# Picking deg instead of dis for gathered rows, and a rearranged start of a GNN and mixture-of-experts kernel

**Profile.** One profiled execution on the slowest core, in us unless ns is written; L12 is line 12 of the kernel. 1 busy time (PEld: TensorE's weight loads), 2 busy tenths in 40 slices (PEclk: granted clock), 3 DMA queues, 4 the chain that ended last, 5 costly groups with the idle time before them and its releaser, 6 DMA issues.

```text
span 673.0 us, 14693 instructions
## 1 busy us (share of the span) xinstructions
PE 633.6 (94%) x3677; PEld 546.9 (81%) x3677; DVE 529.4 (79%) x1657; ACT 350.9 (52%) x723; POOL 433.5 (64%) x1138
## 2 busy tenths in 40 slices
PE   2756999999999999999999999999999999999996
PEld 2534888888888888888888888888888888888884
DVE  7989688888788877888877887788778877887764
ACT  1336566655565555665455555555555545554531
POOL 5456778878788887887755555555555555555552
PEclk9979899999999999999999999999999999999999
DMA  7430444554444455454433342233333433331011
GB/s 177 132 110 16 143 132 158 161 170 148 141 141 141 144 174 167 155 164 162 145 94 95 111 123 94 94 115 117 97 94 109 119 100 94 109 113 61 33 47 51
DMA packets 45867, 79.94 MB, mean 119 GB/s; under 512 B 11190, under 2 KB 11319, under 8 KB 45842
## 3 DMA queue, kind: packets, MB, share of 16 engines
q1 hardware_dynamic: 44082, 73.90, 34.9%
q0 software_dynamic: 1760, 5.77, 2.7%
HBM read 48.34 MB, written 31.31 MB: 118 GB/s over the span
## 4 chain that ended last, share of the span: by engine, by line
PE 85%; DVE 7%; POOL 3%; ACT 2%; issue 2%; DMA 0%; SPq 0%; ACTq 0%; POOLq 0%; DVEq 0%
PE bank L974 68%; PE bank L999 6%; PE bank L968 5%; PE bank L959 2%; PE bank L1016 2%; DVE both L1152 1%; PE bank L1017 1%; DVE both L1167 1%; DVE st L1194 1%; DVE hot_own L1234 1%; POOL rstd L558 1%; DMA cst<-constants_dram 0%; DVE g_stats L1207 0%; DVE hL L1321 0%; POOL g_rstd L536 0%
## 5 line engine op out<-in xcount | busy, mean ns | idle before, releaser
L974 PE MATMUL bank<-wH,split 128*128 128x512 f32 x632 | 212.5, 397 | 0.0
L974 PE MATMUL bank<-w1H,split 128*128 128x296 f32 x632 | 142.0, 299 | 0.3 <-DVE split L1316 0.3
L974 PEld LDWEIGHTS bank<-wH,split 128*128 128x128 f32 x632 | 119.8, 190 | 25.5
L807 ACT ACTIVATE w_nat<-both,shift,scale 128x512 f32<-128x512 f32 x79 | 64.5, 816 | 135.0 <-POOL shift L568 135.0
L974 PE MATMUL bank<-wL,split 128*128 128x512 f32 x316 | 125.7, 398 | 0.0
L974 PEld LDWEIGHTS bank<-w1H,split 128*128 128x128 f32 x632 | 106.6, 188 | 5.1 <-issue 0.9
L800 ACT ACTIVATE both<-bank,dis 128x512 f32<-128x512 f32 x79 | 54.4, 688 | 107.1 <-PE bank L974 107.1
L618 POOL TENSOR_TENSOR both<-both,xr 128x512 f32<-128x512 f32 x79 | 101.8, 1289 | 1.4
L610 POOL TENSOR_TENSOR pick<-same,gw 128x16 f32<-128x16 f32 x79 | 17.1, 216 | 112.4 <-DVE same L1345 111.0
L974 PE MATMUL bank<-w1L,split 128*128 128x296 f32 x316 | 88.3, 299 | 0.0
L1331 DVE COPY lg<-bank 128x8 f32<-128x8 f32 x79 | 13.2, 167 | 88.8 <-PE bank L974 88.2
(11 more groups left out here) (192 smaller groups left out, 1364.9 us busy)
## 6 DMA issues: line engine op xcount, KB each, us to landing
xr<-in_x_dram SPq DMA_DIRECT2D x78, 256.0 KB, 2.7
out_dram<-both SPq DMA_DIRECT2D x78, 256.0 KB, 2.1
win<-edge_rows SPq DMA_DIRECT2D x73, 258.0 KB, 2.8
edge_rows<-staged SPq DMA_DIRECT2D x18, 516.0 KB, 2.7
w_nat<-in_L_gnn_W_dram SPq DMA_DIRECT2D x1, 1024.0 KB, 7.4
edge_rows<-first_rows SPq DMA_DIRECT2D x2, 512.0 KB, 5.2
w_nat<-in_L_ffn_W_dram SPq DMA_DIRECT2D x4, 128.0 KB
w_nat<-in_L_ffn_W_dram SPq DMA_DIRECT2D x1, 512.0 KB
```

The lines of the kernel that those rows point to most:

```text
L807: nc.scalar.activation(z1[:, q, :], x1[:, t.c % RING, :], ACT.Identity, bias=shift[:, 1, q:q + 1], scale=scale[:, 1, q:q + 1]).then_inc(s_ ...
L974: last = mm(out, l, r, start=(i == 0), stop=(i == len(groups) - 1))
```

**Old kernel.**

| | before |
|---|---|
| median of 3 runs | 674.96 us |
| profiled execution: its time, its span | 674.82 us, 673.0 us |
| busy: PE, DVE, ACT, POOL | 633.6, 529.4, 350.9, 433.5 us |
| chain that ended last, share by engine | PE 85%, DVE 7%, POOL 3%, ACT 2%, issue 2% |
| W load (1024 KB), issue to landing | 7.4 us |
| PE busy, 0 to 20, 20 to 40, 40 to 60, 60 to 70 us | 6.69, 14.75, 14.83, 3.73 us |
| PE busy, 300 to 400 us | 99.90 us |

**Task.**

```python
x: (10000, 512); src, dst: 12500 edges, sorted by dst, a self loop for each node among them
# layer 1
n1 = layernorm(x)
row = concat(src, arange(N)); col = concat(dst, arange(N))
deg = segment_sum(ones, row)
dis = rsqrt(deg)
h = n1 @ W.T + b
x = x + relu(segment_sum((dis[row] * dis[col])[:, None] * h[row], col))
# layer 2: 8 experts of 32 hidden units, the best 2 for each row, and a shared one
n2 = layernorm(x)
weights, selected = top_k(n2 @ Wg + bg, 2); weights = softmax(weights)
comb = weights spread over the 8 experts, 0 for those not selected
y[e] = relu(n2 @ W1[e] + b1[e]) @ W2[e] + b2[e]
x = x + sum_e comb[e] * y[e] + 0.5 * (relu(n2 @ Ws1 + bs1) @ Ws2 + bs2)
```

**Change tried.** For each gathered row the kernel picks the integer deg (two bf16 parts) instead of dis (three), and GpSimd takes both roots, deg^-0.5 and (deg * var)^-0.5, by one power (edge_scales). W1 is shifted by its means on TensorE, by products with the identity, between the chunks; its high part is cast by ScalarE and its low part made by GpSimd, where before GpSimd shifted it, ScalarE cast the high part and VectorE made the low part. The one-hots of the first six tiles (own_onehot) move from VectorE to GpSimd. The constants are loaded earlier, W and the bias column behind W1. The wait for the row starts (s_rows) stands one step later, and in the first steps Wmm precedes T1. The diff, cut:

```diff
...
+PREPARE_AT = {0: 2, 1: 3, 3: 4, 5: 5}
+GATHER_AT = {0: 3, 1: 4, 3: 5, 4: 6}
...
+            sp.dma_start(cst[:], consts).then_inc(s_const, 16)
+            sp.dma_start(src_i[:], src.rearrange("(p j) -> p j", p=EP)).then_inc(s_src, 16)
             sp.wait_ge(s_next, 1)
             sp.dma_start(next_i[0:EP - 1, :], dst[1:1 + (EP - 1) * EJ].rearrange("(p j) -> p j", j=EJ)).then_inc(s_nexti, 16)
             sp.dma_start(next_i[EP - 1:EP, 0:EJ - 1], dst[1 + (EP - 1) * EJ:E].rearrange("(p j) -> p j", p=1)).then_inc(s_nexti, 16)
-            sp.dma_start(cst[:], consts).then_inc(s_const, 16)
-            sp.dma_start(src_i[:], src.rearrange("(p j) -> p j", p=EP)).then_inc(s_src, 16)
-            sp.dma_start(w_nat[:], W.rearrange("(o p) i -> p o i", p=P)).then_inc(s_wts, 16)
-
...
-            sp.dma_start(b_col[:], b.rearrange("(o p) -> p o", p=P), allow_slow_non_contiguous=True).then_inc(s_bcol, 16)
-            for t in range(2):
-                load_x(Tile(None, t))
             for c in range(DC):
...
             sp.dma_start(bias1[:, LOGIT:F1], bg.rearrange("(a k) -> a k", a=1)).then_inc(s_small, 16)
-            for t in range(2, 4):
-                load_x(Tile(None, t))
+            sp.dma_start(w_nat[:], W.rearrange("(o p) i -> p o i", p=P)).then_inc(s_wts, 16)
...
+            sp.dma_start(b_col[:], b.rearrange("(o p) -> p o", p=P), allow_slow_non_contiguous=True).then_inc(s_bcol, 16)
+            load_x(Tile(None, 0))
...
-            def edge_rsqrt(k, n=1):
+            def edge_scales(k, n=1):
 
                 j = slice(k.slot, k.slot + n)
-                pool.wait_ge(s_gmv, k.number(n))
-                nc.gpsimd.tensor_tensor(g_var[:, j], g_mv[:, j, 1:2].rearrange("p k a -> p (k a)"), eps[:].to_broadcast([P, n]),
-                                        ALU.add).then_inc(s_gvar, n)
-                pool.wait_ge(s_gvar, k.number(n))
-                nc.gpsimd.tensor_tensor(g_rstd[:, j], g_var[:, j], half[:, 0:n], ALU.pow).then_inc(s_grstd, n)
-
-            def edge_scale(k, n=1):
-
-                j = slice(k.slot, k.slot + n)
-                weights = dis_g[:, k.c:k.c + n] if k.known() else dis_now[:, j]
+                column = lambda a: a.rearrange("p k a -> p (k a)")
                 if k.known():
                     pool.wait_ge(s_dgot, (k.c + n - 1) // J4 + 1)
-                else:
-                    pool.wait_ge(s_dnow, k.number(1 - LEAD - 1 - RING // 2))
-                pool.wait_ge(s_grstd, k.number(n))
-                nc.gpsimd.tensor_tensor(g_scale[:, j], g_rstd[:, j], weights, ALU.mult).then_inc(s_gsc, n)
-                pool.wait_ge(s_gsc, k.number(n))
-                nc.gpsimd.tensor_tensor(g_mean[:, j], g_mv[:, j, 0:1].rearrange("p k a -> p (k a)"), g_scale[:, j], ALU.mult).then_inc(s_gm, n)
+                    nc.gpsimd.tensor_tensor(column(g_pair[:, j, 0:1]), deg_g[:, k.c:k.c + n], tiny[:, 0:n], ALU.add).then_inc(s_dnow, n)
+                pool.wait_ge(s_gmv, k.number(n))
+                nc.gpsimd.tensor_tensor(g_var[:, j], column(g_mv[:, j, 1:2]), eps[:].to_broadcast([P, n]), ALU.add).then_inc(s_gvar, n)
+                pool.wait_ge(s_dnow, k.number(n))
+                pool.wait_ge(s_gvar, k.number(n))
+                nc.gpsimd.tensor_tensor(column(g_pair[:, j, 1:2]), column(g_pair[:, j, 0:1]), g_var[:, j], ALU.mult).then_inc(s_gw, n)
+                pool.wait_ge(s_gw, k.number(n))
+                nc.gpsimd.tensor_tensor(column(g_roots[:, j, :]), column(g_pair[:, j, :]), half[:, 0:2 * n], ALU.pow).then_inc(s_groot, n)
+                pool.wait_ge(s_groot, k.number(n))
+                nc.gpsimd.tensor_tensor(g_mean[:, j], column(g_mv[:, j, 0:1]), column(g_roots[:, j, 1:2]), ALU.mult).then_inc(s_gm, n)
                 pool.wait_ge(s_gm, k.number(n))
-                nc.gpsimd.tensor_tensor(g_shift[:, j], weights, g_mean[:, j], ALU.subtract).then_inc(s_scaled, n)
+                nc.gpsimd.tensor_tensor(g_shift[:, j], column(g_roots[:, j, 0:1]), g_mean[:, j], ALU.subtract).then_inc(s_scaled, n)
+
+            def own_onehot(t):
+
+                if t.c >= 2:
+                    pool.wait_ge(s_sum, t.c - 1)
+                for k in range(FIRST):
+                    last = nc.gpsimd.tensor_scalar(hot_own[:, t.c % 2, k, :], iota, ckey[:, k:k + 1],
+                                                   cst[:, C_BASE + t.c:C_BASE + t.c + 1], ALU.subtract, ALU.is_equal)
+                last.then_inc(s_own, 1)
...
-            pool.wait_ge(s_bcol, 16)
-            nc.gpsimd.tensor_tensor(b_part[:], b_col[:], mean_w[:, 0:1].to_broadcast([P, DC]), ALU.mult).then_inc(s_bpart, 1)
             pool.wait_ge(s_csrc, 1)
-            for k in range(FIRST):
+            for k in range(FIRST + 1):
                 gather(Rows(None, k))
-            edge_rsqrt(Rows(None, 0), FIRST)
-            pool.wait_ge(s_mv[0], 2)
...
+            pool.wait_ge(s_ckey, 1)
+            for t in range(2):
+                own_onehot(Tile(None, t))
+            edge_scales(Rows(None, 0), FIRST)
+            pool.wait_ge(s_mv[0], 1)
+            norms(Tile(None, -2), 0, slice(0, 1), base[:, 0, 0:1])
...
+            def first_layer(some):
+                for c in some:
+                    pool.wait_ge(s_w1H, c + 1)
+                    nc.gpsimd.tensor_tensor(w1L[:, c, :], w1_nat[:, c, :], w1H[:, c, :].bitcast(F32), ALU.subtract).then_inc(s_w1L, 1)
+
+            def second_layer(c):
+                pool.wait_ge(s_w2H, c + 1)
+                nc.gpsimd.tensor_tensor(w2L[:, c, :], w2_nat[:, c, :], w2H[:, c, :].bitcast(F32), ALU.subtract).then_inc(s_w2L, 1)
...
+            pool.wait_ge(s_first, FIRST)
+            first_layer(range(2))
+            pool.wait_ge(s_mv[0], 2)
+            norms(Tile(None, -1), 0, slice(1, 2), base[:, 1, 0:1])
...
+                    edge_scales(prepared)
+                if s.known() and s.c + 2 < OWN:
+                    own_onehot(s.back(-2))
+                if s.known():
+                    if s.c == 0:
+                        first_layer(range(2, DC))
+                    elif s.c < 3:
+                        second_layer(s.c - 1)
+                    elif s.c == 3:
+                        third_group()
                 if s.known() and s.c == RING - 1:
                     pool.wait_ge(s_dgot, K // J4)
                 if gathered:
...
+            act.wait_ge(s_bcol, 16)
+            nc.scalar.activation(b_part[:], b_col[:], ACT.Identity, scale=1.0 / D).then_inc(s_bpart, 1)
+            act.wait_ge(s_m1, 1)
+            nc.scalar.activation(w1_mean, bank[0][:, 0:F1], ACT.Identity, scale=-1.0).then_inc(s_meanc, 1)
...
+
+            first_layer_high(0)
+            shift_w(0)
+            first_layer_high(1)
+            copy_turned(0)
             act.wait_ge(s_degq, 1)
             nc.scalar.activation(deg_root[:], deg[:], ACT.Sqrt).then_inc(s_root, 1)
-
-            for i in range(3):
...
-                act.wait_ge(s_hotT, min(8 * (i + 1), K))
-                n = min(8 * P, K * P - i * 8 * P)
-                nc.scalar.copy(hot_t[:, i * 8 * P:i * 8 * P + n], bank[i][:].bitcast(BF16)[:, 0:n]).then_inc(s_hotTc, 1)
+            shift_w(1)
+            hold_picked(1)
+            first_layer_high(2)
+            first_layer_high(3)
...
                 if s.back(S_T3).exists():
                     high3(s.back(S_T3))
                 if s.back(S_T2).exists():
                     high2(s.back(S_T2))
-                if s.back(-1).exists() and s.at_least(1):
+                if s.back(-1).exists():
                     norm_x(s.back(-1))
-                if s.back(S_W).exists():
+                if s.back(S_W).exists() and not early:
                     relu(s.back(S_W))
...
@@ -864,11 +887,11 @@
                     edge_high(rows)
                 if s.known():
                     if s.c == 0:
-                        first_layer_high()
-                    elif s.c == 1:
-                        hold_dis()
                         second_layer_high()
                     elif s.c == 2:
+                        for g in range(2, K // J4):
+                            hold_picked(g)
+                    elif s.c == 3:
                         nc.scalar.activation(spare[:], deg_root[:, 0:1], ACT.Exp, scale=-1.0)
...
+            def w1_mean_of(some, start):
+                for c in some:
+                    mm(bank[0][:, 0:F1], mean_w[:], w1_nat[:, c, :], start=start and c == 0, stop=False)
+
+            def w1_shifted(c):
+
+                mm(bank[4 + c][:, 0:F1], ident, w1_nat[:, c, :], start=True, stop=False)
+                mm(bank[4 + c][:, 0:F1], ident, w1_mean, start=False, stop=True).then_inc(s_w1v, 1)
+
...
+            chunk(0)
+            chunk(1)
+            pe.wait_ge(s_consts, 12)
+            pe.wait_ge(s_small, 16 * 9)
+            w1_mean_of(range(2), True)
+            chunk(2)
+            w1_mean_of(range(2, DC), True)
+            mm(bank[0][:, 0:F1], minus_w[:], bias1[:], start=False, stop=True).then_inc(s_m1, 1)
```

(227 more changed lines are left out.)

183 lines of the change are left out of this document (81 added, 102 removed).

**Forecast.** TensorE was taken to set the pace from about 100 us, with gains only from its waits at the start: 4 + 5 + 5 - 1 = 13, less 0.5, so 12.5 us off 674.96 gives 662.5 us, range 654.5 to 670.

**Outcome.** Slower: a run takes 3.0% more time than it did.

The changed kernel takes 695.09 us (median of 4 runs, 694.50 to 695.76) against 674.74 us before: 20.35 us more, a ratio of 1.030 (95% interval 1.028 to 1.032). The profiled execution took 694.50 us, its span is 692.7 us.

What follows compares the result with a forecast made beforehand.

Steps and rivals of the forecast that it cites:

- heavier GpSimd: GpSimd, with one-hots and other work added by the change: predicted to take 0.5 us off the gain.
- way to the slow side: W and bias late, last chunk and gathers 8 us later; GpSimd holds first steps 8 us more: about 677 us; slower 0.08.
- 4 us and 5 of the 6.27 us: TensorE's waits before the first transposes (one-hots, 4.18 us) and the fourth tile's (row starts, 6.27): gains of 4 and 5 us.
- Together 5 us: Before the first edge sums: deg picked instead of dis shortens the path, prologue starts about 1 us sooner; 5 us gained.
- The loads of W and the bias behind W1: W and bias land near 20 us, ScalarE waits before copying W1's means for TensorE's last chunk: about 1 us lost.

**Why the prediction was wrong.**

A gain of 12.5 us, to 662.5 us, was forecast; the kernel became 20.35 us slower, 695.09 us. The step that failed: the sum counted the waits of TensorE that the change takes away as gain, and put the new order of work in the first six steps at 0.5 us, for a heavier GpSimd, and the new place of the product at nothing. The runs show 17.45 us for that order.

- **The main cause of the outcome is the order of work in the first six steps, not the prologue.** Undoing or moving four things in that order, all else of the change kept, takes 17.45 of the 20.35 us away: 695.09 to 677.64 us. Every engine runs its stream in order, so what is put ahead of a tile's link in the chain delays that tile. The four: the product with W ahead of the next tile's transposes, the one-hots on GpSimd behind norms and edge scales, the gathers of later edge rows at the ends of steps 0 and 1, and the copies of the picked degrees at the end of step 2. One after another they give 5.91, 4.64, 4.76 and 2.14 us; how the sum is shared out depends on the order in which they are undone.
- **The order of the product was not counted at all.** Putting it back, with the relu, gives 5.91 us; the same order put alone into the kernel before costs 7.73 us (682.51 us). With transposes first, ScalarE and VectorE split their result while TensorE runs the product of the tile before. With the product first, the split comes when TensorE has nothing left to do: its waits for the low part of the second transposes were 2.58 and 2.92 us in the changed kernel, 0.30 us, once, before.
- **"The heavier GpSimd takes 0.5."** GpSimd makes a pair of one-hots in 1.59 us, where VectorE took 0.57 us in its steps; but its place in the stream costs more than its length. The pair ends 0.10 us before the edge sums that had waited 4.70 us, and again 0.10 us before those that had waited 3.99 us. Moved ahead of the norms, still on GpSimd, they give 3.32 us alone, 684.54 against 689.18 us (4.64) where the order is back too; what they would give back on VectorE was not tried. The forecast's own way to the slow side had GpSimd hold the first steps for 8 us: its one-hots and gathers, moved, gave 4.64 and 4.76 us, so that half of it came true, by their place in the stream. The Trainium skill, in GPSIMD Engine Reference, section Engine selection, calls GpSimd roughly line-rate for one-input operations. Here the trace differs, with 1.59 against 0.57 us, 2.8 times VectorE's time, and the measurement decides.
- **"4 us and 5 of the 6.27 us" for two waits of TensorE.** The wait for the first tiles' one-hots, 4.18 us ahead of the first transposes, fell to 1.38: 2.8 us came. The wait for the row starts, 6.27 us ahead of the fourth tile's transposes, did go as a wait for row starts. But the same transposes now stood behind one-hots, a gather, copies and the product of the tile before, and came 11.58 us later. That the wait would end earlier if its last releaser moved was assumed; which releaser came next was not looked for. The first of the two waits was also not plainly the price of one-hots on VectorE: the pair that made it took 4.17 us, where a pair in the steps took 0.57, and GpSimd ran its shift of W1 from 41.63 to 44.72 us beside it. That one engine held the other up is not shown. From the timeline of VectorE before:

```profile
40.64 4.17 DVE L1234 TENSOR_SCALAR hot_own<-cst,ckey 128x128 fp32r<-128x128 f32 x2
...
50.41 0.57 DVE L1234 TENSOR_SCALAR hot_own<-cst,ckey 128x128 fp32r<-128x128 f32 x2
```

- **"Together 5 us" before the first edge sums**, from a shorter path to the gathered rows and a prologue that starts 1 us sooner. They came 1.49 us sooner (39.29 against 40.78). The prologue did not start sooner: the constants landed earlier, but the shifted edge list was issued later and took their place, and the first one-hots start at 7.15 us as against 7.17. Dis was off the path, as forecast, but the gathers' indices came 3.15 us later (26.83 against 23.68), VectorE stood 0.82 and 0.62 us for the gathered rows, and the edge scales began 0.95 us after their statistics (34.91 against 33.96), behind GpSimd's first four one-hots.
- **The loads of W and the bias behind W1, put at 1 us lost: wrong in kind, and right in size by luck.** W1's four issues took 2.79 us, not 7.21, and the bias had landed at 14.3 us, so the last chunk was not held by loads, and the 8 us that the forecast's way to the slow side gave them did not come. The packed lists still came 0.88 us later (23.92 against 23.04 us), because W1's mean and shift run on TensorE between the chunks: the last chunk starts at 22.15 us, before it was 21.24.
- **TensorE's clock carries some of it on.** From the first tile's transposes to the eighth's the mean granted clock was 0.83, before 0.91, and TensorE was busy 49.63 us there for 251 matmuls in the trace, before 45.60 us for 262. Over 70 to 80 us, behind waits of 3.99 and 6.85 us, it was 0.63; before it was 0.85 there. At the lower of its two levels (1.2 GHz) successive 512-column matmuls start 0.43 us apart (75.16, 75.59), at the upper (2.4 GHz) 0.23 (59.24, 59.47). TensorE: Matmul & The Clock Gate in the Trainium skill, section "Wait — 56ns, not 53.3ns?", gives 426.7 and 215.7 ns for this; the trace agrees at the lower level and is some 7% above it at the upper. No run separates the clock's share of the loss.
- **What stays open.** From the eighth tile's transposes to those of tile 76 the changed kernel loses another 3.86 us (15.51 us behind there, 19.37 here), some 0.06 us a tile; every run that keeps the rest of the change loses about as much, 3.35 us with all four put right (0.71 us ahead of before at the eighth tile, 2.64 behind at tile 76). The kernel before with nothing but the product put ahead of the transposes loses none (7.22 and 7.14 us behind). So it belongs to another part of the change, and it accounts for the 2.96 us by which the kernel with all four put right is still slower than before; which part was not tried. Waits are about half of it: from 130 to 600 us TensorE stood idle for 2.13 us in the changed kernel, 0.39 us before. Open too is where the head start goes: with all four put right the first transposes start 3.47 us sooner than before (42.68 against 46.15), the eighth tile's only 0.71 us.

**What to carry to other kernels.**

Before work is moved to an engine with idle time, look for the place in that engine's stream, and ask which tile's chain passes behind it: here 1.6 us of one-hots behind the norms made TensorE wait 4.70 and 3.99 us in two steps. When steps overlap, keep the instruction that feeds other engines (the transposes) ahead of the long one that only uses TensorE. And when a long wait is taken away, find the releaser that came second before counting the wait as gain: here each one that was put right uncovered the next; the first two together gave 10.55 us, the third 4.76 and the fourth 2.14 us.

**What was not expected of the hardware.**

The same four issues of W1's load took 7.21 us on the queue engine when the load of W (1024 KB) and two tiles of x stood ahead of them, and 2.79 us when only the constants and the edge lists did; so the time to issue a load was no property of the load alone here, and what set it no run shows. The trace gives a 128x4 product with a constant on GpSimd 10.88 us in the kernel before, while VectorE made its one-hots in bf16; on ScalarE it took 0.20 us. That VectorE's work held it up is not shown. And the profile can mark a wait as "issue" that a GpSimd operation ends: the tell is its end 0.10 us before.
